# Row scalars of the attention layers as extra columns of their projections, and a new interleaving of the two streams

### Which function is being tuned?

```python
def gat(x, adj, W, a1, a2):                  # layer 0, each head and the output of layer 1, layer 3
    Wh = x @ W                               # 512 x 128 (layer 0) or 512 x 256
    e = leaky((Wh @ a1)[:, None] + (Wh @ a2)[None, :])   # the row scalars: equal to x @ (W @ a)
    return softmax(where(adj > 0, e, -inf)) @ Wh

x = layernorm(x + concat(gat0(x), x @ W0))
h = elu(concat(heads(x)));  out = elu(gat(h, adj, W_out, ...))
x = layernorm(x + layernorm(out + ffn(out)) * gamma + beta)
x = layernorm(x + deg * (x @ Wi + b) + adj @ (x @ Wj))
x = layernorm(x + gat3(x))
```

### What does the change do?

The scalar weights `W @ a` are kept as extra columns of the projection weights: 8 ahead of head 0's 256 (264 columns), 2 behind those of the output projection, of layer 3 (258) and of layer 0 (130). The separate matmuls (`scalars`, `scalar_rows`, `rows_turn`) and what VectorE did on their results are gone. A wider tile no longer fits twice into a bank, so V0H, VO and V3 are made in four row tiles instead of two halves, and V0 in two instead of one; each has its own ScalarE copy, VectorE subtraction and a small VectorE copy of the scalar columns. The order of the instructions in the bodies of all engines is laid out anew.

```diff
 PE_A = in_turn(
-    "A", ("x1T", 0), ("x1T", 1), "fH", ("V0H", 0), ("V0H", 1), ("V1H", 0), ("V1H", 1), ("V2H", 0), ("T0H", 0),
-    ("T0H", 1), ("V2H", 1), ("V3H", 0), ("V3H", 1), ("x0T", 0), ("x0T", 1), ("T1H", 0), ("T1H", 1), "f0",
-    ("T2H", 0), ("T2H", 1), "V0", ("T3H", 0), ("T3H", 1), "fO", ("VO", 0), ("VO", 1))
+    "A", ("x1T", 0), ("x1T", 1), ("V0H", 0), ("V0H", 1), ("V0H", 2), ("V0H", 3), ("V1H", 0), ("V1H", 1),
+    ("V2H", 0), ("T0H", 0), ("T0H", 1), ("V2H", 1), ("V3H", 0), ("V3H", 1), ("x0T", 0), ("T1H", 0), ("x0T", 1),
+    ("T1H", 1), ("V0", 0), ("V0", 1), ("T2H", 0), ("T2H", 1), ("T3H", 0), ("T3H", 1), ("VO", 0), ("VO", 1),
+    ("VO", 2), ("VO", 3))
...
 DVE_A = in_turn(
-    "A", ("x1T", 0), ("x1T", 1), "fH_high", "fH", ("V0H", 0), ("V0H", 1), ("V1H", 0), ("V1H", 1), "h0",
-    ("V2H", 0), ("T0H", 0), ("T0H", 1), ("V2H", 1), ("V3H", 0), ("V3H", 1), ("x0T", 0), "h1", ("x0T", 1),
-    ("T1H", 0), "f0_high", "f0", ("T1H", 1), "h2", ("T2H", 0), "x0sum", "V0", ("T2H", 1), "h3",
-    ("T3H", 0), ("T3H", 1), "fO_high", "fO", "ln0_stats", "ln0_aggr", "ln0_var", "ln0_out",
-    ("VO", 0), ("VO", 1))
+    "A", ("x1T", 0), ("x1T", 1), ("V0H", 0), ("V0H", 1), ("V0H", 2), "fH", ("V0H", 3), ("V1H", 0), ("V1H", 1),
+    "h0", ("V2H", 0), ("T0H", 0), ("T0H", 1), ("V2H", 1), "h1", ("V3H", 0), ("V3H", 1), ("x0T", 0), ("T1H", 0),
+    ("x0T", 1), ("T1H", 1), ("x0sum", 0), ("V0", 0), "f0", ("x0sum", 1), ("V0", 1), "h2", ("T2H", 0), ("T2H", 1),
+    "h3", ("T3H", 0), ("T3H", 1), ("VO", 0), ("VO", 1), "ln0_stats", ("VO", 2), "ln0_aggr", "fO", ("VO", 3),
+    "ln0_var", "ln0_out")
...
-        w0, wh, wo = split_sb("w0", KD * D0), split_sb("wh", KD * H * D), split_sb("wo", KH * D)
+        w0, wh = split_sb("w0", KD * (D0 + 2)), split_sb("wh", KD * (2 * H + H * D))
+        wo, w3 = split_sb("wo", KH * (D + 2)), split_sb("w3", KD * (D + 2))
...
-            def scalars(free, done, n, step, left, s):
-
-                nk, w = WA[s][1:]
-                dst = free(n, step)
-                for i in range(NI):
-                    for k in range(nk):
-                        for part in range(2):
-                            mm = pe.matmul(dst[:, i * 2 * w:(i + 1) * 2 * w],
-                                           tiles(left[part], N)[:, k, i * P:(i + 1) * P], wa_of(s, k),
-                                           start=k == part == 0, stop=k == nk - 1 and part == 1)
-                mm.then_inc(done, 1)
+            def row_tile(free, done, n, name, i, left, nk, right, width):
+
+                rows_times(free(n, (name, i))[:, 0:width], left, nk, right, i).then_inc(done, 1)
...
-            def scalar_rows(n):
-
+            def v_out(n, i):
                 pe.wait_ge(dve_a, DVE_A.at(n, ("T3H", 1)))
-                dst = free_a(n, "fO")[0:4, :]
-                for k in range(KH):
-                    for part in range(2):
-                        mm = pe.matmul(dst, wa_of("O1", k), tiles(hT[part], N)[:, k, :],
-                                       start=k == part == 0, stop=k == KH - 1 and part == 1)
-                mm.then_inc(rows_full, 1)
-
-            def rows_turn(n):
-
-                pe.wait_ge(rows_copied, n + 1)
-                dst = a_bank_of(n, "fO")
-                for i in range(NI):
-                    mm = pe.matmul(dst[:, 4 * i:4 * i + 4], scalar_row[:, i * P:(i + 1) * P], ident[0:4, 0:4],
-                                   start=True, stop=True)
-                mm.then_inc(pe_a, 1)
-
-            def v_out(n, m):
-                pe.wait_ge(dve_a, DVE_A.at(n, ("T3H", 1)))
-                half(free_a, pe_a, n, "VO", m, hT, KH, lambda b: tiles(wo[b], D))
+                row_tile(free_a, pe_a, n, "VO", i, hT, KH, lambda b: columns(wo[b], D + 2, 0, D + 2), D + 2)
...
-            def scalars(n, s, step, stream="a"):
-
-                raw, nh = fcols[s], WA[s][2] // 2
...
-                dve.tensor_copy(raw[:, :, :], F[:, :, 0, :]).then_inc(done, 1)
-                dve.wait_ge(done, tally.at(n, f"{step}_high"))
-                dve.tensor_tensor(raw[:, :, :], raw[:, :, :], F[:, :, 1, :], ALU.add).then_inc(done, 1)
-
-            def copy_rows(n):
-                dve.wait_ge(rows_full, n + 1)
-                dve.tensor_copy(scalar_row[:, :], a_bank_of(n, "fO")[0:4, :]).then_inc(rows_copied, 1)
...
+            def row_scalars(n, s, i):
+
+                step = {"H": ("V0H", i), "O1": ("VO", i), "L0": ("V0", i), "L3": ("V3", i)}[s]
...
+                copied = dve.tensor_copy(dst, src)
+                if i == (1 if s == "L0" else NI - 1):
+                    copied.then_inc(done, 1)
+
+            def row_tile_low(n, name, i, dst, at):
+                split_a(n, (name, i), tiles(dst[1], D)[:, i, :], tiles(dst[0], D)[:, i, :], at=at)
...
                     weighted("L0", n, 0)
                     turn("L0", n, 2)
-                if b:
-                    scalars_b(n)
                 if a:
                     t_head(n, 3, 0)
+                if b:
+                    x3_turn(n, 1)
+                if a:
                     t_head(n, 3, 1)
...
                 if b:
+                    v_last(n, 0)
+                if a:
+                    v_out(n, 0)
+                if b:
+                    v_last(n, 1)
+                if a:
+                    v_out(n, 1)
...
                 if a:
+                    low("H1", n, 2)
+                    mask_max("H3", n, 0)
+                    mask_max("H3", n, 1)
                     t_head(n, 0, 1)
-                    shifts("H2", n)
-                    low("H1", n, 2)
...
```

More of the change, by code:

```diff
@@ L232, in tiles, with columns, body_of, stage_of @@
             return operand[:, :].rearrange("p (k n) -> p k n", n=width)
-        def wa_of(s, k):
-            at, _, w = WA[s]
-            return wa[:, 2 * (at + k * w):2 * (at + (k + 1) * w)]
-        def wa_part(s, part):
-            at, nk, w = WA[s]
-            return wa[:, 2 * at:2 * (at + nk * w)].rearrange("p (k s c) -> p s k c", s=2, c=w)[:, part, :, :]
+        def columns(w, width, at, count):
+            return w[:, :].rearrange("p (k c) -> p k c", c=width)[:, :, at:at + count]
+        def body_of(name, part):
+            return {"w0": lambda: columns(w0[part], D0 + 2, 0, D0), "wo": lambda: columns(wo[part], D + 2, 0, D),
+                    "wh": lambda: columns(wh[part], 2 * H + H * D, 2 * H, H * D),
+                    "w3": lambda: columns(w3[part], D + 2, 0, D), "w1": lambda: columns(w1[part], D, 0, D),
+                    "w2": lambda: columns(w2[part], D, 0, D)}[name]()
+        def wa_part(s, part):
+            return {"L0": lambda: columns(w0[part], D0 + 2, D0, 2), "O1": lambda: columns(wo[part], D + 2, D, 2),
+                    "H": lambda: columns(wh[part], 2 * H + H * D, 0, 2 * H),
+                    "L3": lambda: columns(w3[part], D + 2, D, 2)}[s]()
+        def stage_of(name, src):
+            width = {"w0": D0, "wh": H * D}.get(name, D)
+            return src.rearrange("p (k c) -> p k c", c=width)
         def wa_raw_of(s):
@@ L488, in tile_b, with row_tile_a @@
                 split_b(n, (name, k), tiles(dst, N)[:, k, :], bias)
+            def row_tile_a(n, name, i, dst, at):
+                act.wait_ge(pe_a, PE_A.at(n, (name, i)))
+                act.activation(tiles(dst, D)[:, i, :], a_bank_of(n, (name, i))[:, at:at + D], ACT.Copy)\
+                    .then_inc(act_a, 1)
             def v_head(n, h, m):
@@ L618, in body @@
                 if a:
+                    leaky("H3", n, 2)
+                    t_head(n, 1, 1)
+                    elu_parts("H2", n, 0)
                     high("H2", n, 3)
[L620 to L625, removed]
+                if pre:
+                    v_first(n, 0)
+                if a:
+                    exp("H3", n, 0)
+                    leaky("H3", n, 3)
+                    elu_parts("H2", n, 1)
+                    exp("H3", n, 1)
                 if b:
                     tile_b(n, "mj", 0, VB[0])
+                if pre:
+                    v_first(n, 1)
                 if a:
[L629 to L632, removed]
+                    elu_parts("H2", n, 2)
+                    high("H3", n, 0)
                 if b:
@@ L953, in x3_turn, with v_last @@
                 transposed(free_b, pe_b, n, ("x3T", c), xb, c)
-            def scalars_b(n):
+            def v_last(n, i):
                 pe.wait_ge(dve_b, DVE_B.at(n, ("x3T", 1)))
-                scalars(free_b, pe_b, n, "f3", xTb, "L3")
-            def v_last(n, m):
-                pe.wait_ge(dve_b, DVE_B.at(n, ("x3T", 1)))
-                half(free_b, pe_b, n, "V3", m, xTb, KD, lambda b: tiles(w3[b], D))
+                row_tile(free_b, pe_b, n, "V3", i, xTb, KD, lambda b: columns(w3[b], D + 2, 0, D + 2), D + 2)
             def body(n):
@@ L1080, in body @@
                     t_head(n, 2, 1)
+                if b:
+                    message(n, "mi", 1)
+                if a:
+                    weighted("H3", n, 0)
                 if b:
```

(140 more changed lines are left out.)

467 lines of the change are left out of this document (233 added, 234 removed), and 11 rows, old and new, of tables (ACT_A, DVE_B).

### What did one profiled run look like?

One profiled execution on the slowest core, in us unless ns is written; L12 is line 12 of the kernel. 1 busy time (PEld: TensorE's weight loads), 2 busy tenths in 40 slices (PEclk: granted clock), 3 DMA queues, 4 the chain that ended last, 5 costly groups with the idle time before them and its releaser, 6 DMA issues.

```text
span 2017.7 us, 41284 instructions
## 1 busy us (share of the span) xinstructions
PE 1877.2 (93%) x15384; PEld 1800.8 (89%) x15384; DVE 1605.0 (80%) x4506; ACT 1390.4 (69%) x3011; POOL 287.7 (14%) x187
## 2 busy tenths in 40 slices
PE   2899999999999999999999999999999999999856
PEld 2789999999999999999999999999999999999845
DVE  7667878788787978878797887879788787978644
ACT  2577768587776858777685877768587776858512
POOL 2001111120111112011111201111020111102020
PEclk6799999999999999999999999999999999999977
DMA  4000000000000000000000000000000000000000
GB/s 146 11 2 12 1 22 2 22 1 1 22 1 22 2 22 1 2 22 1 22 2 22 1 2 22 2 22 2 22 1 2 22 1 22 1 12 1 1 11 11
DMA packets 22644, 26.24 MB, mean 13 GB/s; under 512 B 1072, under 2 KB 21424, under 8 KB 22320
## 3 DMA queue, kind: packets, MB, share of 16 engines
q1 hardware_dynamic: 22448, 23.60, 3.8%
HBM read 15.21 MB, written 8.39 MB: 12 GB/s over the span
## 4 chain that ended last, share of the span: by engine, by line
PE 78%; DVE 16%; issue 3%; ACT 2%; DMA 0%; POOL 0%; SPq 0%; DVEq 0%; POOLq 0%; ACTq 0%
PE bank L730 50%; PE bank L774 7%; PE bank L835 5%; PE bank L850 4%; DVE work L1368 4%; PE bank L947 3%; PE bank L900 3%; DVE bn_b L1346 2%; PE bank L764 2%; PE bank L799 2%; DVE PT_low L1254 2%; DVE low_top L1235 1%; DVE deg_b L1171 1%; DVE work L1391 1%; DVE hT_low L1277 1%
## 5 line engine op out<-in xcount | busy, mean ns | idle before, releaser
L730 PE MATMUL bank<-VH_high,PT_high 128*128 128x256 f32 x1280 | 375.3, 293 | 18.5 <-DVE PT_low L1254 18.3
L730 PE MATMUL bank<-VH_high,PT_low 128*128 128x256 f32 x1280 | 356.9, 279 | 0.0
L730 PE MATMUL bank<-VH_low,PT_high 128*128 128x256 f32 x1280 | 356.4, 278 | 0.0
L457 ACT ACTIVATE PT_high<-bank 128x512 fp32r<-128x512 f32 x448 | 267.4, 600 | 121.7 <-PE bank L774 103.6
L1254 DVE TENSOR_TENSOR PT_low<-bank,PT_high 128x512 fp32r<-128x512 f32 x448 | 304.4, 685 | 54.2 <-ACT PT_high L457 54.2
L1227 DVE CUSTOM_DVE_ANT_0 GP<-bank,mask 128x512 f32<-128x512 f32 x448 | 298.4, 686 | 47.0 <-issue 32.9
L449 ACT ACTIVATE GP<-GP,shift 128x512 f32<-128x512 f32 x448 | 324.6, 727 | 16.3 <-DVE shift L1238 14.1
L730 PEld LDWEIGHTS bank<-VH_high,PT_high 128*128 128x128 f32 x1280 | 241.7, 189 | 26.3 <-DVE PT_low L1254 23.3
L774 PE MATMUL bank<-ident,GP 128*128 128x128 f32 x1792 | 263.1, 274 | 0.7 <-ACT GP L449 0.6
L730 PEld LDWEIGHTS bank<-VH_low,PT_high 128*128 128x128 f32 x1280 | 241.9, 189 | 0.0
L730 PEld LDWEIGHTS bank<-VH_high,PT_low 128*128 128x128 f32 x1280 | 241.5, 189 | 0.0
(11 more groups left out here) (171 smaller groups left out, 5371.8 us busy)
## 6 DMA issues: line engine op xcount, KB each, us to landing
work<-in_x SPq DMA_DIRECT2D x16, 512.0 KB, 4.7
out_x<-work SPq DMA_DIRECT2D x16, 512.0 KB, 3.2
work<-in_adj SPq DMA_DIRECT2D x1, 1024.0 KB, 5.6
GP<-in_L_gnn_W_heads SPq DMA_DIRECT2D x2, 512.0 KB, 7.0
work<-in_L_gnn_a_heads SPq DMA_DIRECT2D x1, 1024.0 KB, 9.5
GP<-in_L_gnn_W_out SPq DMA_DIRECT2D x1, 1024.0 KB, 11.7
work<-in_L_gnn_W SPq DMA_DIRECT2D x1, 512.0 KB, 12.4
work<-in_L_gnn_w SPq DMA_DIRECT2D x2, 256.0 KB, 9.2
```

The source lines that it names most:

```text
L457: act.activation(PT[0][:, i % T_RING, :, :], T_bank[i % T_RING][:, :] .rearrange("p (j n) -> p j n", n=P), ACT.Copy).then_inc(high_done, 1)
L730: mm = pe.matmul(dst, left(a), right(b), start=first and m == 0, stop=last and m == 2)
```

### What were the times without the change?

| | |
|---|---|
| median of 3 runs | 2020.4 us |
| profiled execution, its own time | 2019.51 us |
| span of the profile | 2017.7 us |
| PE busy | 1877.2 us, 93% |
| PEld busy | 1800.8 us, 89% |
| DVE busy | 1605.0 us, 80% |
| ACT busy | 1390.4 us, 69% |
| POOL busy | 287.7 us, 14% |
| DMA | 26.24 MB, mean 13 GB/s |

### What happened to the run time?

Run time stayed within half a per cent, down by 0.23%.

| | before | after |
|---|---|---|
| median of 15 runs | 2020.33 us | 2016.0 us |
| ratio | | 0.9977, 95% interval 0.9969 to 0.9985 |
| span of the profile | 2017.7 us | 2013.5 us |
| PE busy | 1877.2 us | 1801.9 us |
| mean granted clock | 0.97 | 0.952 |

The kernel is faster by 0.23%, 4 us, where 130 us were forecast. The matmuls did go: 75 us of PE busy time are gone. They did not reach the end.

The account below looks back on a forecast made before the run. The prediction took TensorE to bound the kernel: 9.8 us less 0.2 for extra columns less 1.6 idle time gives 8.0 us a body, 128 us over 16, so 1892 us. It predicted 1890 us, range 1868 to 1925.

Parts of the forecast that it names:

- The price of the scalar matmuls: In each of 16 bodies, three groups of 1.69 us, one of 3.71 and one of 0.98 go, together 9.8 us.
- the wider projections: Extra columns in 24 matmuls of 264 and 120 of 258 add about 0.2 us a body; layer-0 ones free.
- VectorE's load: VectorE's work in a body doesn't get lighter: 98.2 us before, 99.5 estimated, with 14 small copies and split subtractions.
- The 256-column subtractions: On VectorE, six 512-column subtractions become twelve of 256 columns, at 408 ns instead of 686 for twice the width.
- the idle time added: With VectorE at over 90% of a body, TensorE's idle time grows from 2.9 to about 4.5 us.
- case for a slower kernel: Split row tiles and VectorE's load make its queue the bound: 10 us or more a body, about 2030 us; slower 0.03.
- faster at all: Whole kernel: faster by over 0.2%, chance 0.96.
- The clock: In a loop body TensorE was taken as busy at full granted clock; the sum has no term for falls.

### Why was the prediction wrong: TensorE's spared time turned into waits and half clock?

**The cause.** The change takes 10 us of TensorE work out of each loop body of 117.6 us, and the body gets shorter by 0.6 us. TensorE was busy for 97.5% of a body before, but VectorE and ScalarE, which feed it in a fixed order, were only a little behind, and the chain of waits moved to them: TensorE's share of it fell from 78 to 43%. The clearest measurement is the kernel before with nothing changed but 8.5 us a body of the scalar matmuls left out: it took 1979.2 us, 41 us less and not 136. Of the 8.5 us a loop body gained 1.85; 4.7 came back as long waits of TensorE, 1.65 were lost at half clock, 0.3 in small delays. In the changed kernel 4.5 us a body came back as long waits, 2.1 as small delays, and 2.7 in gaps at half clock. The other 37 us between 1979.2 and the changed kernel's 2016.0 belong to the split row tiles with their copies, to the new order, or to both; no run separates these.

**The price of the scalar matmuls was right.** The prediction took 9.8 us a body for the separate scalar matmuls, less 0.2 us for the wider projections. TensorE's own work fell by 10.0 us a body, and matmuls of 258 columns start 120 to 121 ns apart, 3 more than those of 256.

**VectorE's load came out a little lower than estimated.** The prediction added the small copies and the split tiles to its 98.2 us a body and came to 99.5; 96.7 were measured. The 256-column subtractions took 414 ns each, close to the 408 assumed.

**The step that failed is the idle time added.** Of the 9.6 us of work saved in a body the prediction let TensorE's idle time take back 1.6, from 2.9 to 4.5 us, and counted the other 8.0 as time. PE's idle time in a body is 7.0 us after the change, and to that come the small delays and the clock: together 9.3 us came back and not 1.6. The prediction had seen that TensorE and VectorE were both 96% busy between 660 and 685 us, and that a saving on one of them buys nothing there unless the other's work moves; it had the mechanism and not its size. Its case for a slower kernel, 10 us or more a body lost in waits for low parts, named the same mechanism and had nearly the right loss. How little a saving is worth beside a full VectorE shows where the wide group of matmuls had stood: VectorE was busy there for 3.9 of 4 us with maxima and the low part that TensorE's next product needs, and when 3.5 us of the group were left out, TensorE waited 2.0 us for that low part. That the kernel came out faster at all, as forecast, hangs on 4 us of 130.

**The clock was not in the sum.** The prediction put the clock at nothing. Before, the granted clock stayed at 2.4 GHz through all the loop bodies. After, it fell to 1.2 GHz once or twice in a body, each time behind a wait of TensorE of 2 to 3 us. With those two waits filled by 39 matmuls whose result nobody reads, no loop body of the stretch looked at had a fall and the kernel took 1999.3 us instead of 2016.0: the falls cost about 17 us. (The Trainium skill, "TensorE: Matmul & The Clock Gate", section "HAM oscillation — how this bites in real kernels", describes waits on DMA, longer than these, behind which the array is throttled again and again; this trace agrees in the pattern, with waits on VectorE of 2.2 and 2.9 us.)

**No single wait holds the gain, and the order is a part of it.** The same columns in the old order, moved only as far as they had to be, took 2224.9 us, so the new order is worth 209 us against that; but two moves within it gained 18 us more. Each of the changed kernel's two large waits has a cause of its own, and each was removed. GpSimd's addition of beta ran beside a 4-column operation of VectorE; with the addition moved back the operation took 0.16 us instead of 2.29 and that wait went, but the addition now held the output of a norm and the kernel took 2018.6 us. With the layer-0 norm's output moved forward the other wait went, waits for low parts of the scores took its place, and the kernel took 2015.2 us. With both it took 1997.2 us: the long waits were no shorter, 9.0 us a body against 8.1, but the gaps at half clock fell from 2.7 to 0.9 us. Bodies without a fall stood at 115.2 us there and at 115.6 with the waits filled.

**VectorE's load is a part of it, not all.** With 10 us of VectorE work a body left out the changed kernel took 1989.3 us, 27 less, and the one before 2009.8, 11 less. The waits shrank by 3.9 us a body after the change and by 0.5 before it, so VectorE had become the closer neighbour; but in the profiled run, the slowest of four, 3.0 of the 3.9 went to more time at half clock.

**What stays open.** Which loop of steps holds the body near 115 us at full clock is not shown. With VectorE's work complete no body got below some 114.1 us, and that was in the kernel before with the scalar matmuls left out, in the two bodies without a fall. No run made ScalarE's work lighter, whose share of the chain rose from 2 to 13%, and none had the old scalar matmuls in the new order. Nor is it shown how much a better order of the same steps could get out of the 10 us, or why the stretch behind the loop bodies got 6 us longer.

### What carries over to other kernels?

A busy share of 97% on one engine says that it is the bound now, not by how much: look at the next engine's load in the same stretch before a saving is counted as time. Where both are full, leave the work out as a trial before it is rebuilt; here one such run left 8.5 us out of each body and gained 1.9. And after each change to a TensorE-bound loop look at the granted clock: here two new waits of 2 to 3 us cost about 1.3 us more a body behind them.

### What did the runs show of the hardware that was not expected?

- A VectorE operation with two inputs in SBUF stood still while GpSimd's addition of 1024 columns ran: 2.29 us for 4 columns, ending at 685.04 us where the addition ended at 685.01, and 0.16 us once the addition was moved. The Trainium skill, "SBUF — State Buffer", section "Who interferes with whom", states this for such an instruction against a GpSimd instruction that reads SBUF; this trace agrees. The norm's output was held too, 3.42 us for four operations instead of some 1.4.
- The sum of such holds was the same before and after, 3.9 and 3.7 us a body over the shortest times. What changed is what stood behind them.
- With less work on VectorE the clock fell more: 9.0 us a body at 1.2 GHz instead of 4.3 in the profiled run, with the two large waits unchanged and less around them. What the falls depend on beside the waits is not shown here.
- A matmul of 4 or 16 moving columns starts the next one after 112 ns, one of 256 columns after 117, one of 512 after some 233 (medians at full clock): up to 256 the columns were nearly free here, the separate matmul was not.
